# A windowed attention block in float32 on one core: contraction rows padded to 128, and operand rows in a new order

**Trace summary.** One profiled execution on the slowest core, in us unless ns is written; L12 is line 12 of the kernel. 1 busy time (PEld: TensorE's weight loads), 2 busy tenths in 40 slices (PEclk: granted clock), 3 DMA queues, 4 the chain that ended last, 5 costly groups with the idle time before them and its releaser, 6 DMA issues.

```text
span 336.6 us, 5235 instructions
## 1 busy us (share of the span) xinstructions
PE 294.4 (87%) x1980; PEld 201.8 (60%) x1980; DVE 165.6 (49%) x435; ACT 129.2 (38%) x245; POOL 84.4 (25%) x131
## 2 busy tenths in 40 slices
PE   0799979999889778878888878699898999999996
PEld 0433376557466556656566556448766657868696
DVE  4953384126567567646675677246489211111011
ACT  1144654223546456535553555453001444140400
POOL 3294631003001133303341433470046600000000
PEclk9999998999959999979997999858755699999999
DMA  6660042994005679765864585830000000101011
GB/s 185 172 159 0 2 81 50 177 179 83 1 2 100 121 127 167 126 127 99 173 139 103 105 170 147 214 90 13 14 0 1 0 2 0 47 2 47 0 49 47
DMA packets 19409, 27.94 MB, mean 83 GB/s; under 512 B 6052, under 2 KB 16196, under 8 KB 17560
## 3 DMA queue, kind: packets, MB, share of 16 engines
q1 hardware_dynamic: 16840, 24.95, 34.9%
q0 software_dynamic: 2016, 2.46, 3.8%
q10 hardware_dynamic: 528, 0.20, 0.4%
HBM read 5.81 MB, written 1.57 MB: 22 GB/s over the span
## 4 chain that ended last, share of the span: by engine, by line
PE 60%; DMA 21%; SPq 8%; DVE 6%; issue 2%; ACT 1%; ACTq 0%; DVEq 0%
DMA qop<-bias 16%; PE ps L1229 12%; PE ps L1244 9%; PE ps L933 7%; PE ps L988 6%; PE ps L968 5%; PE ps L1193 3%; PE ps L1022 3%; PE ps L1087 2%; PE ps L1061 2%; SPq L300 2%; DMA qop<-shift_rest 2%; SPq L301 2%; PE ps L917 2%; PE ps L1134 2%
## 5 line engine op out<-in xcount | busy, mean ns | idle before, releaser
L756 DVE TENSOR_REDUCE nmax<-ps 98x2 f32<-98x392 f32 x96 | 53.4, 566 | 41.3 <-PE ps L1022 39.9
L1022 PE MATMUL ps<-kop,qop 126*98 126x196 f32 x192 | 39.2, 291 | 10.8 <-DMA qop<-bias 8.3
L565 ACT ACTIVATE pm<-ps 98x784 f32<-98x784 f32 x48 | 39.4, 830 | 18.5 <-PE ps L1061 18.4
L1022 PEld LDWEIGHTS ps<-kop,qop 126*98 126x98 f32 x192 | 25.7, 176 | 22.3 <-DMA qop<-bias 12.3
L1244 PE MATMUL ps<-w2t,gl 128*128 128x192 f32 x192 | 32.0, 328 | 0.0
L1061 PE MATMUL ps<-qop,kop 128*98 128x196 f32 x192 | 29.0, 278 | 3.3 <-DMA qop<-shift 2.5
L1244 PEld LDWEIGHTS ps<-w2t,gl 128*128 128x128 f32 x192 | 31.1, 190 | 0.7 <-issue 0.7
L761 DVE TENSOR_REDUCE nmax<-ps 120x1 f32<-120x316 f32 x48 | 23.1, 485 | 15.9 <-PE ps L1028 14.6
L633 ACT ACTIVATE gl<-ps,b 128x512 f32<-128x512 f32 x24 | 16.4, 688 | 35.2 <-PE ps L1229 35.1
L437 POOL DMA_DIRECT2D den<-osb x11 | 7.1, 645 | 80.8 <-ACT osb L582 80.8
L1061 PEld LDWEIGHTS ps<-qop,kop 128*98 128x98 f32 x192 | 23.9, 186 | 5.2 <-DMA qop<-shift 2.6
(11 more groups left out here) (129 smaller groups left out, 457.9 us busy)
## 6 DMA issues: line engine op xcount, KB each, us to landing
qop<-bias SPq DMA_DIRECT2D x8, 448.0 KB
kop<-hl SPq DMA_DIRECT2D x12, 280.5 KB
qop<-hl SPq DMA_DIRECT2D x12, 256.0 KB
kop<-hl SPq DMA_DIRECT2D x12, 140.2 KB
bias<-in_x SPq DMA_DIRECT2D x4, 384.0 KB, 4.6
qop<-hl SPq DMA_DIRECT2D x12, 128.0 KB
xres<-in_x SPq DMA_DIRECT2D x2, 768.0 KB, 7.4
out<-xn SPq DMA_DIRECT2D x8, 192.0 KB, 2.0
```

Source lines behind the costliest of these rows:

```text
L565: a.activation(pm[0:HALF, gi], ps[0:HALF, b0:b0 + 2, 0:2 * WIN], ACT.Exp).then_inc(s["exp_done"], 1)
L756: v_.tensor_reduce(nmax[0:HALF, h % 2, 2 * n:2 * n + 2], ps[0:HALF, bank, 0:2 * WIN].rearrange("p (t k) -> p t k", t=2), AX.X, ALU.max, ne ...
L1022: o = mm(ps[0:HALF, bank, WIN * t:WIN * (t + 1)], q[0:R_MAX, WIN * n + HALF * t:WIN * n + HALF * (t + 1)], kk[0:R_MAX, WIN * n:WIN * (n + ...
```

**Starting point.**

- median of 3 runs: 338.98 us (336.39 to 343.41)
- the profiled execution's own time: 338.49 us
- its span, first to last instruction: 336.6 us
- granted TensorE clock, mean: 0.912
- busy, share of the span: PE 87%, weight loads (PEld) 60%, DVE 49%, ACT 38%, POOL 25%
- DMA: 27.94 MB in 19409 packets
- a head's five loads: 256.0, 128.0, 280.5, 140.2 and 448.0 KB

**Computes.**

```python
shortcut = x
h = layer_norm(x, ln1_g, ln1_b)                        # eps 1e-6
win = windows of 14 x 14 of pad(h)                      # N = 196 tokens
q, k, v = win @ qkv_w + qkv_b                           # 12 heads of 16
attn = einsum('bnd,bmd->bnm', q * 16 ** -0.5, k)
bias_h = einsum('bhwc,hkc->bhwk', rq, Rh)               # q against relative tables
bias_w = einsum('bhwc,wkc->bhwk', rq, Rw)
attn = softmax(attn + bias_h[..., :, None] + bias_w[..., None, :])
x2 = shortcut + (attn @ v) @ proj_w + proj_b            # real tokens alone
m = gelu(layer_norm(x2) @ mlp_w1 + mlp_b1) @ mlp_w2 + mlp_b2    # 192 -> 768 -> 192
return x2 + m
```

**Change tried.**

1. **Rows padded to 128.** The tensors `ht1`, `wq1`, `wqp[1]`, `wp1`, `on1` and `w11l` get 128 partitions instead of 64. The lower 64 of `ht1`, `wq1`, `wp1` and `on1` are set to zero by four new memsets on POOL: `ht1` and `wq1` at the start, ahead of its wait for the weights; `wp1` after the late loads; `on1` after head 10's output is stored, once `pm`, whose place it now shares, is free. `htw[1]` is copied and `wqp[1]` written on 128 partitions. `w11l` becomes the low part of all of `w11`, of which both halves hold the same weights, so that L1229's fifth product also adds low weights times the low part of the activations. The products L933, L988, L1124, L1193 and the fifth of L1229 then have 128 rows. L998, L1115 and the scores stay as they were. New waits: VectorE's and PE's for the memsets (`ht_zero`, `wp_zero`), and POOL's own.
2. **Operand rows in another order.** Rows 0 to 15: q high, k low. 16 to 71: biases. 72 to 77: masks. 94 to 125: q high and low, k high twice. 126, 127: the shifts, as before. The loads keep their number, order, sizes and sources. The constant rows are now 16 to 93 and 126, 127 of `kop` and 72 to 93 of `qop`: eight DMAs a slot instead of five, and three instead of two into `kst`.

Numbers of rows in a slot's loads, by half of the partitions, before: `qop` 48 + 16 of the biases below row 64, 40 above; `kop` 48 below. After: `qop` 16 + 48 of the biases below, 32 + 8 above; `kop` 16 below, 32 above.

```diff
-R_BIAS = 3 * KD
+R_BIAS = KD
 R_MASK = R_BIAS + 4 * WS
 R_MAX = ROWS - 2
+R_HIGH = R_MAX - 2 * KD
...
-            ("w11", [P, MLP]), ("w11s", [P, MLP], F32R), ("w11l", [C - P, MLP], F32R), ("w2t", [P, 6, C]),
-            ("wp0", [P, C]), ("wp1", [C - P, C]), ("on0", [P, T]), ("rb", [P, 2, C]),
+            ("w11", [P, MLP]), ("w11s", [P, MLP], F32R), ("w11l", [P, MLP], F32R), ("w2t", [P, 6, C]),
+            ("wp0", [P, C]), ("wp1", [P, C]), ("on0", [P, T]), ("rb", [P, 2, C]),
...
-        _, (on1,) = room(split, ("on1", [C - P, T]))
+        _, (pm,) = room(pm_at, ("pm", [P, 4, 2, 2 * WIN]))
+        _, (on1,) = room(pm_at, ("on1", [P, T]))
...
+                    for r0, r1 in ((R_BIAS, R_HIGH), (R_MAX, ROWS)):
+                        sp.dma_start(k[r0:r1, dst:dst + n * w].rearrange("p (i t) -> p i t", i=n),
...
                 src = hl[tq][rq:P:A8, :, 0:T]
-                sp.dma_start(q[0:2 * KD], src).then_inc(sl, 16)
-                sp.dma_start(q[2 * KD:R_BIAS], src[:, 0]).then_inc(sl, 16)
+                sp.dma_start(q[R_HIGH:R_MAX], src).then_inc(sl, 16)
+                sp.dma_start(q[0:R_BIAS], src[:, 0]).then_inc(sl, 16)
                 src = hl[tk][rk:P:A8]
-                sp.dma_start(k[0:2 * KD], src[:, 0:1].to_broadcast([KD, 2, KCOLS])).then_inc(sl, 16)
-                sp.dma_start(k[2 * KD:R_BIAS], src[:, 1]).then_inc(sl, 16)
+                sp.dma_start(k[R_HIGH:R_MAX], src[:, 0:1].to_broadcast([KD, 2, KCOLS])).then_inc(sl, 16)
+                sp.dma_start(k[0:R_BIAS], src[:, 1]).then_inc(sl, 16)
...
+            for n, a_ in enumerate((ht1, wq1)):
+                g.memset(a_[C - P:P], 0.0).then_inc(s["ht_zero"], 1)
+                pool.wait_ge(s["ht_zero"], n + 1)
             pool.wait_ge(s["w_in"], 2 * 16)
...
             pool.wait_ge(s["late_in"], N_LATE)
+            g.memset(wp1[C - P:P], 0.0).then_inc(s["wp_zero"], 1)
+            pool.wait_ge(s["wp_zero"], 1)
...
             store_heads_output(HEADS - 2)
-
+            pool.wait_ge(s["xpb_ready"], NCH)
+            pool.wait_ge(s["pv_done"], 4 * HEADS - 2)
+            g.memset(on1[C - P:P], 0.0).then_inc(s["wp_zero"], 1)
+            pool.wait_ge(s["wp_zero"], 2)
...
-                    for kc, (wt, r) in enumerate(((wq0, P), (wq1, C - P))):
-                        o = mm(ps[0:n, VALUE_BANKS[u % 4], C * k:C * (k + 1)], htw[kc][0:r, c0:c0 + n], wt[:, 2 * C:3 * C],
+                    for kc, wt in enumerate((wq0, wq1)):
+                        o = mm(ps[0:n, VALUE_BANKS[u % 4], C * k:C * (k + 1)], htw[kc][:, c0:c0 + n], wt[:, 2 * C:3 * C],
...
-                    o = mm(ps[:, 2, m:m + 1], w11[0:C - P, P * m:P * (m + 1)], vec[0:C - P, B2B:B2B + 1], start=False, stop=True)
+                    o = mm(ps[:, 2, m:m + 1], w11[:, P * m:P * (m + 1)], vec[:, B2B:B2B + 1], start=False, stop=True)
...
                     if u == 0:
                         pe.wait_ge(s["b1_ready"], 1)
+                        pe.wait_ge(s["wp_zero"], 2)
...
-                             (w11s, h2s[:, c % 2]), (w11l, h2s[0:C - P, c % 2]))
+                             (w11s, h2s[:, c % 2]), (w11l, h2s[:, c % 2]))
```

More of the change, by code:

```diff
@@ L264, in _ @@
             load_x(1)
-            for wt, r0, r1 in ((wq0, 0, P), (wq1, P, C)):
+            for wt, r0, r1 in ((wq0, 0, P), (wq1[0:C - P], P, C)):
                 sp.dma_start(wt[:], qkv_w[r0:r1]).then_inc(s["w_in"], 16)
@@ L346, in _ @@
                                          den_parts[:, k, l]).then_inc(s["rd0_in"], 16)
-                    for dst, src in ((wp1[:], proj_w[P:C]), (w10[:], mlp_w1[0:P]), (w11[0:C - P], mlp_w1[P:C]),
+                    for dst, src in ((wp1[0:C - P], proj_w[P:C]), (w10[:], mlp_w1[0:P]), (w11[0:C - P], mlp_w1[P:C]),
                                      (w11[C - P:P], mlp_w1[P:C]), (w2t[:], mlp_w2.rearrange("(m p) c -> p m c", p=P))):
@@ L695, in window_order @@
                 dve.wait_ge(s["ht1_ready"], c + 1)
-                for kc, (ht, r) in enumerate(((ht0, P), (ht1, C - P))):
-                    v_.tensor_copy(htw[kc][0:r, 2 * c * WIN:2 * (c + 1) * WIN].rearrange("p (i h w) -> p i h w", i=2, h=WS),
+                dve.wait_ge(s["ht_zero"], 1)
+                for kc, ht in enumerate((ht0, ht1)):
+                    v_.tensor_copy(htw[kc][:, 2 * c * WIN:2 * (c + 1) * WIN].rearrange("p (i h w) -> p i h w", i=2, h=WS),
                                    natural(ht, 2 * c, 2)[:, :, 0:WS, 0:WS]).then_inc(s["htw_ready"], 1)
                 if c == NCH - 1:
-                    for kc, (ht, r) in enumerate(((ht0, P), (ht1, C - P))):
-                        for o, i in rest_views(htw[kc][0:r], ht):
+                    for kc, ht in enumerate((ht0, ht1)):
+                        for o, i in rest_views(htw[kc], ht):
                             v_.tensor_copy(o, i).then_inc(s["htw_ready"], 1)
@@ L832, in _ @@
                                     ALU.subtract).then_inc(s["w1_split"], 1)
[L833 removed]
+            v_.scalar_tensor_tensor(w11l[:], w11[:], vec[:, G2B:G2B + 1], w11s[:], ALU.mult,
                                     ALU.subtract).then_inc(s["w1_split"], 1)
```

36 lines of the change are left out of this document (18 added, 18 removed).

**Predicted.** The prediction took PE to follow on PE outside attention and to wait for operand loads in the loop over heads. From 338.5 us it took 4.0 + 4.8 + 8.2 + 4.5 + 3.5 = 25.0, giving 313.5, about 314, range 304 to 326.

**Effect.** Change in run time: -6.1%.

The changed kernel takes 317.66 us (median of 4 runs, 314.93 to 318.39), the kernel before 340.34 us beside it: a ratio of 0.939 (95% interval 0.928 to 0.951), faster by 22.7 us by the medians and by 20.6 us by the ratio. A launch can fall in a slower state of the chip, and the ratios, unlike the medians, are taken without such launches. The forecast was 314 us in a range of 304 to 326. The profiled execution's span is 315.2 us, that of before was 336.6.

The account below looks back on a forecast made before the run.

Parts of the forecast that it names:

- Project, -4.0: At L933, 128 rows in place of alternating 128 and 64 save 4.0 us (bounds 3 and 4.5).
- another row count: On PE, a weight load of another row count isn't prefetched beneath the running product; 0.19 us per change.
- Values, -4.8: At L988, 5.4 us less for 80 entries, 0.6 taken off for head 0's bias rows: 4.8 us (bounds 3.4 and 6).
- The layout, -4.5: In the loop over heads, the new operand row order saves 0.5 us for each of nine loads (bounds 0 and 8.1).
- Rival 1: In the loop over heads, the layout gives nothing: 318 us; chance 22%.
- Rival 2: Loads stop mattering, each 0.9 us or more quicker, and the clock rises with the first projections: 305 us; chance 13%.
- Rival 4: Slower: the bias rows, last to land, get slower in the lower half; 354 us at 4 us per head; chance 3%.
- The hidden layer, -8.2: At L1229, groups of five go from 1.54 to 1.17 us: 9.4 us, less 1.2 given back (bounds 6 and 9.4).
- The give-back: At L1229, two ScalarE copies between gelus make PE wait for its bank in three chunks: 3 x 0.4 = 1.2 us.
- The clock, -3.5: the step that failed: After the wait for `rd`, full clock some 7 us sooner saves 3 us in L1229, half a microsecond in transposes.
- The parts put at nothing: The new memsets, the additional constant DMAs and `htw`, `w11l` and L1124 on more rows cost nothing.

Follow-up runs that it names:

- e4_row_counts: The changed kernel with the fifth product of each hidden group at 32, 64, 96, 97, 112 or 128 rows, one count per m: 317.4 us in one run.
- e1_layout_only: The kernel before with only the new order of the operands' rows, all 64-row products kept: 335.11 us, ratio 0.988 to the kernel before.
- e10_operands_upper: The changed kernel with all q and k rows above row 64 and the bias rows at 0 to 55, same loads: 322.89 us, 0.949 of the kernel before.
- a2_after_again: The changed kernel run once more, unaltered: 318.65 us, ratio 0.936 to the kernel before.
- e2_rows_only: The changed kernel with the operands' rows in their old order, all 128-row products kept: 324.34 us, ratio 0.953 to the kernel before.

**Why the prediction was right, and where it was not.**

The total came out right, 314 against 317.7 us; the steps behind it did so in part.

**Project, -4.0.** L933 took 12.47 + 6.13 + 6.57 us for its 48 entries and takes 10.54 + 5.15 + 6.05 now: 3.4 us, and 0.3 more in the transposes between them, which run at the full clock sooner: 3.8. 0.45 of it goes again in one of the copies that follow, and 3.3 are left at the first product of the relative biases. The step held. One sign that I had named for it did not: the idle time before L947's weight loads is 10.9 us, not about 1. The products stand 10.54/24 = 0.439 us apart, as predicted from L1244 of before, so this idle time holds nothing up. It was no measure of the loss there; the spacing of the products was. And the reading "another row count" was too wide: by `e4_row_counts` it is a count of 64 or less beside one of 96 or more.

**Values, -4.8.** Gained: 5.4 us up to head 3's first load. The sum was close by luck, because two terms were off in opposite ways. Head 0's scores wait for their bias rows: PE stands 1.7 us at 58.00, where I took off 0.6 and named more than 1 us as a sign of error. The load of 448 KB took 4.85 us from its issue; my least was 0.89 + 2.5 = 3.4, from the bytes and a rate. And I had overlooked that a score product is one of 126 rows behind a value product of 64. In the kernel before the two entries of L1022 between value groups took 0.35 us:

```profile
64.24 0.35 PE ps L1022 x2
64.59 1.81 PE ps L988 x8
```

and now they take 0.18 or 0.19: six times 0.17 us, 1.0 us that no term held. The distance from one value group to the next fell from 2.17 to 1.49 us, not to 1.81 - 0.48 + 0.35 = 1.68.

**The layout, -4.5.** From head 3's first load to head 11's first score 98.96 us became 94.38, 4.6 us less; the experiments have 0.53 us per head, where I had taken 0.5, the middle of bounds from 0 to 0.9; that the middle is what came is luck. The reason is not shown. I had the first four loads pass faster than 201 and 177 GB/s, and they don't: 213 GB/s in both kernels from 1 to 5 us after the first issue. What is shown is that the rows' place in the halves is what counts (`e1_layout_only`, `e10_operands_upper`). What it took away is the wait at L1080, 4.0 to 0.4 us; the wait for the bias rows was 8.3 and is 10.8 us, one of them that of head 0. Rival 1 is dropped by `e1_layout_only` and `e10_operands_upper`. Rival 2 needed loads that no longer count, and they still do. Rival 4 did not occur. Not found as said: the period fell from 11.0 to 10.6 us, not to 10.2. I had compared with one period of 10.75 us, which is one of the shorter ones; and the landing after the last issue varies from 4.5 to 7.8 us over the heads, so one such number was no good measure.

**The hidden layer, -8.2.** From the first gelu to the end 72.2 us became 63.3 in seven of the kernels with full rows: 8.9 us. I had taken 9.4 for PE and given back 1.2 for ScalarE's two copies between gelus. The 9.4 isn't the same sum as the 8.9: it had all 24 groups, two of which lie in front of the gelu. The 22 behind it gave 7.2 us (33.8 to 26.6), the second layer 0.6, the transposes 0.3, and PE came to its third group 0.8 us later after that gelu in the kernel before. The give-back did not occur: PE has at most one wait for gelu, the one at the third group. So the net of 8.9 against 8.2 is close in part by luck.

**The clock, -3.5: the step that failed.** The rise came sooner, by 9.5 us rather than 7 (17.6 instead of 27.1 us after the wait for `rd`). It was worth nothing, and in this execution the clock fell once more behind the stall, which cost 1.2 us (64.5 against 63.3 from the gelu on). The forecast had PE alone set this stretch and named VectorE as a limit only for a rise right after the first projections. It summed up VectorE's busy time, 19.8 of 27.1 us, but not its chain of dependent work: L863's 1.5 us wait on nothing that PE does. The chain fixed the first gelu at 24 us after the wait for `rd`, and the third group needs the bank that this gelu frees. So PE's savings in its first two groups, and what the clock gave them, went into a wait. 8.2 + 3.5 = 11.7 were predicted after the wait for `rd`, 7.8 came.

**The parts put at nothing.** The memsets and the additional constants are hidden as said: from the loop's end to the wait for `rd` the two kernels differ by 0.3 us.

The sum: 25.0 us predicted, 21.4 found in the spans. Of the 11.7 for the hidden layer and the clock 3.9 did not come; the other terms, 13.3, came to 13.6.

**What to carry to other kernels.**

A product whose rows stay within the first 64, next to one that reaches beyond them, costs 0.19 us at each change (measured with 32 and 64 rows beside 128), more than the 0.16 us of an entry of 192 columns; pad with zeros where the spare rows cost nothing, and count every neighbour, scores between values too. Before pricing a faster engine in a stretch, follow the other chains into the point where they meet: if one of them ends within half a microsecond, the gain is that half microsecond. And when a tiny instruction takes nine times its usual time, look at what the neighbouring engine runs in that moment.

**What the runs showed of the hardware that I had not expected.**

- The border in the cost of a row change lies between 64 and 96 rows: 96 beside 128 is free (0.2 us of idle time over 4), 64 beside 128 has 0.35 us in front of each load (1.4 us over 4).
- VectorE's L876 on 128 x 4 elements took 1.53 us beside a GpSimd add of 768 columns, and 0.17 us without it.
- In two of four executions a stall of 3.1 us in PE was followed by a granted clock of 0.50, in the changed kernel's for 3.4 us, in which the products of the next groups started 0.43 us apart instead of 0.23. It cost 1.2 us there and 2.5 in the other (`a2_after_again`). In the two others, `e2_rows_only` and `e10_operands_upper`, the clock stayed at full behind the same stall.
- The issue of head 3's first k load on SP took 0.59 us behind small loads and 1.84 us behind one of 448 KB; putting the largest load first made the operands land 2.0 us later for head 3 and 1.0 us on the mean of seven heads.
